# Paged attention with half of each batch's value pages fetched by SyncE, and new work at three stage boundaries

**Trace summary.** The page is one execution under the profiler, slowest core; times in us unless marked ns, Lnnn a source line. Parts: engine busy times, 40 slices in busy tenths (PEclk is TensorE's granted clock), DMA queues, the critical chain, the costliest instruction groups (busy, mean ns, idle before and its releaser), DMA issues. The chain is left out here.

```text
span 1729.9 us, 33897 instructions
## 1 busy us (share of the span) xinstructions
PE 1641.0 (95%) x10824; PEld 1410.6 (82%) x10824; DVE 1119.4 (65%) x2951; ACT 957.1 (55%) x2413; POOL 387.6 (22%) x371
## 2 busy tenths in 40 slices
PE   2897999999999899999959999999999999799999
PEld 2886888888888788888849999999999999677775
DVE  8404444554446557777758989999998999634442
ACT  3223233232332256666649999999999999612210
POOL 1000000000000156656532232233233233122210
PEclk9998999999999999999979999999999999899999
DMA  7631022201210433443579989989989999385401
GB/s 233 202 116 45 24 67 67 67 17 49 67 61 25 149 119 108 129 132 103 158 238 303 305 284 302 305 284 299 308 287 296 306 297 289 96 266 141 127 3 49
DMA packets 239259, 290.63 MB, mean 168 GB/s; under 512 B 18634, under 2 KB 182890, under 8 KB 239210
## 3 DMA queue, kind: packets, MB, share of 16 engines
q1 hardware_dynamic: 220778, 222.89, 40.9%
q0 software_dynamic: 18432, 67.12, 11.7%
HBM read 237.43 MB, written 50.41 MB: 166 GB/s over the span
## 5 line engine op out<-in xcount | busy, mean ns | idle before, releaser
L1517 PE MATMUL p_val<-probs_t,vals 128*128 128x128 f32 x2048 | 275.3, 278 | 1.6 <-DMA vals<-in_v_pages,rows_now 0.6
L1517 PEld LDWEIGHTS p_val<-probs_t,vals 128*128 128x128 f32 x2048 | 250.4, 193 | 9.2 <-ACT x_res L1382 8.0
L1447 DVE CUSTOM_DVE_ANT_0 probs<-p_score,mask 128x544 f32<-128x544 f32 x256 | 184.4, 720 | 45.9 <-issue 41.7
L1350 ACT ACTIVATE probs<-probs,low 128x544 f32<-128x544 f32 x256 | 190.5, 744 | 13.5 <-DVE low L1447 13.4
L450 PE MATMUL p_score<-wo_hi,q_hi 128*128 128x288 f32 (+1 forms) x512 | 174.2, 340 | 11.0 <-DVE wo_lo L1435 10.2
L1025 POOL TENSOR_TENSOR w_lo<-w_raw,w_hi 128x512 fp32r<-128x512 f32 x44 | 57.6, 1314 | 566.9 <-DVE w_hi L1063 550.8
L1435 DVE TENSOR_TENSOR wo_lo<-keys,wo_hi 128x544 fp32r<-128x544 f32 x256 | 183.7, 718 | 0.0
L1345 ACT ACTIVATE wo_hi<-keys 128x544 fp32r<-128x544 f32 x256 | 165.8, 648 | 15.2 <-PE p_score L452 14.5
L1496 PE MATMUL p_turn<-cst,probs 128*128 128x128 f32 x1024 | 157.3, 276 | 9.2 <-ACT probs_t L1358 5.6
L450 PE MATMUL p_tile<-w_hi,y_hi 128*128 128x512 f32 x384 | 159.1, 414 | 4.6 <-PEq L463 2.4
L452 PE MATMUL p_tile<-w_hi,y_lo 128*128 128x512 f32 x384 | 152.1, 396 | 0.0
(11 more groups left out here) (204 smaller groups left out, 3592.0 us busy)
## 6 DMA issues: line engine op xcount, KB each, us to landing
keys<-in_k_pages SPq DMA_DIRECT2D x512, 128.0 KB, 4.3
qk_new<-stage SPq DMA_DIRECT2D x80, 256.0 KB, 2.3
x_res<-qk_new SPq DMA_DIRECT2D x32, 512.0 KB, 5.5
o_new<-x_res SPq DMA_DIRECT2D x32, 512.0 KB, 3.5
w_raw<-in_w_vkq_t SPq DMA_DIRECT2D x12, 1024.0 KB, 5.6
w_raw<-in_w_qkv_t SPq DMA_DIRECT2D x10, 1024.0 KB, 8.4
toep<-kpad SPq DMA_DIRECT2D x32, 256.0 KB, 4.4
w_raw<-in_w_dense_t SPq DMA_DIRECT2D x8, 1024.0 KB, 5.5
```

Of the source, the lines that this page charges most:

```text
L1350: nc.scalar.activation(probs[:, i % 8, :], probs[:, i % 8, :], ACT.Exp, bias=low[:, i % 4:i % 4 + 1], scale=-1.0, accum_out=total[:, i % 4 ...
L1447: v.tensor_tensor_reduce(out=probs[:, i % 8, :], in0=score_at(i % 2, slice(0, KEYS)), in1=mask[:, i // HK, :], scale=1.0, scalar=3e38, op0 ...
L1517: mm = pe.matmul(p_val[:, h, half * P:(half + 1) * P], vals[:, slot, c, k * D:(k + 1) * D], probs_t[:, i % 2, c, :], start=(c == 0 and hal ...
```

**Starting point.**

| what | value |
|---|---|
| time, median of 3 runs | 1729.88 us (1727.39 to 1731.41) |
| the profiled execution: its own time, its span | 1731.97 us, 1729.9 us |
| busy share of the span: PE, PEld, DVE, ACT, POOL | 95%, 82%, 65%, 55%, 22% |
| projection to q, k, v ends on PE (last turn) | 876.3 us |
| paged attention on PE, first to last product | 886.5 to 1502.4 us |
| output projection on PE, from its first product | 1511.8 us |
| ffn on PE | 1699.2 to 1726.6 us |
| DMA queue of SP: packets, MB, share of 16 engines | 220778, 222.89 MB, 40.9% |
| DMA queue of POOL's indirect transfers | 18432, 67.12 MB, 11.7% |

**Reference program.**

```python
def _L0_cond2_ref(x, Wq, Wk, Wv, Wo, q_norm_w, k_norm_w, k_cache, v_cache, block_table, cache_seqlens):
    q = jnp.einsum('bsd,ed->bse', x, Wq).reshape(bsz, seqlen, HQ, D)      # k, v alike
    ...                                                                  # rmsnorm and rope of q and k
    kc = k_cache[block_table].reshape(bsz, L, HK, D)
    vc = v_cache[block_table].reshape(bsz, L, HK, D)
    k_all = jnp.concatenate([kc, k], axis=1)
    v_all = jnp.concatenate([vc, v], axis=1)
    ...
    scores = jnp.einsum('bqhd,bkhd->bhqk', q, k_all) * SCALE
    scores = jnp.where(valid[:, None, None, :], scores, -1e+30)
    probs = jax.nn.softmax(scores, axis=-1)
    o = jnp.einsum('bhqk,bkhd->bqhd', probs, v_all)
    return jnp.einsum('bse,de->bsd', o.reshape(bsz, seqlen, HQ * D), Wo)

x = x + _L0_attn_ref(_L0_cond_ref(x, ...), ...)        # two earlier stages, not touched by the diff
x = x + _L0_ffn_ref(_L0_cond2_ref(x, ...), ...)        # ffn: x W^T + bias + a LoRA term
```

**Modification.** Four things are changed. (1) Value pages: SP fetches 8 of a batch's 16 value pages, each as a transfer of 32 rows of 4 KB at a page number read from the table, and POOL issues two indirect transfers in place of four. (2) From the projection to the attention: the queries and new keys of batch 0 are loaded while the projection's last stores are still being issued, and the cache lengths are loaded and cast there too. (3) From the attention to the output projection: the first half of the first head is split in four pieces, with a wait on each piece, in place of one. (4) The ffn: its weights and the output projection's result are split into high and low parts, and each product is three fp32r passes in place of one float32 product.

```diff
@@ cached_qkv, sync (last body)
+                    if last and i == TT + 3:
+                        sp.wait_ge(x_kept, 16)
+                        sp.wait_ge(stored[0], 16 * ((m - 1) * PAIR // 4 + TT // 4 + 1))
+                        tables.load_new(sp, 0, x_res[:, 0, :], tables.keys_0, tables.kq_in_0, qk)
@@ cached_attention
-        VALS = 16 * (NPP // 4)
+        BY_SP = 2
+        VALS = 16 * (NPP // 4 - BY_SP)
+        PAGES_IN = 16 * 4 * BY_SP
@@ cached_attention, sync
-                    if not (first and slot == 0):
-                        numbers = tables.page_numbers(nc, b)
+                    numbers = tables.page_numbers(nc, b)
                     if not first:
                         sp.wait_ge(k_lo_ready, (b - 1) * HK)
-                    mine = qk[bass.ds(b, 1), :, :].rearrange("o d n -> (o d) n")
-                    sp.dma_start(queries[:, slot, :], mine[:, KW:KW + HQ * S]).then_inc(done, 16)
-                    sp.dma_start(keys[slot][:, NPP, :, :].rearrange("p h s -> p (h s)"), mine[:, 0:KW]).then_inc(done, 16)
-                    if first and slot == 0:
-                        sp.dma_start(len_i[:, :], io["cache_len"].partition_broadcast(P)).then_inc(len_in, 16)
-                    else:
+                    if not (first and slot == 0):
+                        tables.load_new(sp, b, queries[:, slot, :], keys[slot], done, qk)
                         tables.load_keys(sp, numbers, range(NPP), keys[slot], done, k_pages)
                     row = sp.snap(b * S)
+                    if not first:
+                        sp.wait_ge(val_done, (b - 1) * HK)
+                    for j in range(4 * BY_SP):
+                        sp.dma_start(vals[j % 4 * PSIZE:(j % 4 + 1) * PSIZE, slot, j // 4, :],
+                                     v_pages[bass.ds(numbers[j], 1), :, :].rearrange("o t n -> (o t) n")).then_inc(vals_paged[slot], 16)
                     if not first:
                         store(m - 1, slot)
@@ cached_attention, gpsimd
-                    for n in range(NPP // 4):
+                    for n in range(BY_SP, NPP // 4):
                         gather(vals[:, slot, n, :], rows_now[:, slot, n:n + 1], v_flat, vals_gathered[slot])
@@ output_ffn, scalar (vector alike, with first_lo)
+                        if start and hf == 0:
+                            for g in range(G):
+                                at = slice(g * S, (g + 1) * S)
+                                nc.scalar.activation(o_hi[:, halves[0], at], o_raw[0][:, halves[0], at], ACT.Copy).then_inc(first_hi, 1)
+                            continue
@@ output_ffn, scalar, after the last head's weights
+            act.wait_ge(ffn_ready, 1)
+            act.wait_ge(out_done, OT * (HK - 1))
+            nc.scalar.activation(w_hi[:, 0, :, :], w_ffn[:, :, :], ACT.Copy).then_inc(ffn_hi_ready, 1)
+            for i in range(OT):
+                if i % EC == 0:
+                    act.wait_ge(out_done, OT * (HK - 1) + i + EC)
+                act.wait_ge(out_added, OT * (HK - 1) + i + 1)
+                nc.scalar.activation(y_part(o_hi, i), y3[:, i % EC, tokens[i // EC]], ACT.Copy).then_inc(y_hi_ready, 1)
@@ output_ffn, tensor
+                if i % EC == 0:
+                    pe.wait_ge(y_lo_ready, EC * (i // EC + 1))
                 for c in range(EC):
-                    mm = pe.matmul(p_out[:, i % 4, :], w_ffn[:, c, i % EC * P:(i % EC + 1) * P],
-                                   y3[:, c, tokens[i // EC]], start=(c == 0), stop=(c == EC - 1))
+                    to = slice(i % EC * P, (i % EC + 1) * P)
+                    mm = three_pass(pe, p_out[:, i % 4, :], w_hi[:, 0, c, to], w_lo[:, 0, c, to],
+                                    y_part(o_hi, i // EC * EC + c), y_part(o_lo, i // EC * EC + c), c == 0, c == EC - 1)
```

More of the change, by code:

```diff
@@ L837, in __init__ @@
         self.pages_f = sb("pages_f", [P, B * NPP])
+        self.len_i = sb("len4_i", [P, B], I32)
+        self.len_f = sb("len4_f", [P, B])
         self.rows = sb("rows", [P, B, NPP // 4], I32)
@@ L843, in __init__ @@
         self.table_in = sem("table_in")
+        self.len_ready = sem("len_ready")
         self.pages_ready = sem("pages_ready")
@@ L859, in load_keys, with load_new @@
                          k_pages[bass.ds(numbers[j], 1), :, :].rearrange("o d n -> (o d) n")).then_inc(done, 16)
+    def load_new(self, sp, b, queries, keys, done, qk):
+        mine = qk[bass.ds(b, 1), :, :].rearrange("o d n -> (o d) n")
+        sp.dma_start(queries, mine[:, HK * S:(HK + HQ) * S]).then_inc(done, 16)
+        sp.dma_start(keys[:, NPP, :, :].rearrange("p h s -> p (h s)"), mine[:, 0:HK * S]).then_inc(done, 16)
     def make_rows(self, v, cst):
-        v.wait_ge(self.table_in, 16)
+        v.wait_ge(self.table_in, 32)
+        v.tensor_copy(self.len_f[:, :], self.len_i[:, :]).then_inc(self.len_ready, 1)
         v.tensor_scalar(self.pages[:, :], self.pages[:, :], 0, PAGES - 1, ALU.max, ALU.min).then_inc(self.pages_ready, 1)
@@ L932, in _ @@
             sp.dma_start(tables.pages[:, :], io["block_table"].partition_broadcast(P)).then_inc(tables.table_in, 16)
+            sp.dma_start(tables.len_i[:, :], io["cache_len"].partition_broadcast(P)).then_inc(tables.table_in, 16)
             for bq in range(4):
@@ L1178, in cached_attention @@
         sem = lambda name: ctx.enter_context(nc.semaphore(name))
-        KW = HK * S
         NEW = 4
@@ L1188, in cached_attention @@
         rows, rows_now = tables.rows, tables.rows_now
-        len_i = sb("len4_i", [P, B], I32)
-        len_f = sb("len4_f", [P, B])
         mask = sb("mask", [P, 2, KEYS])
@@ L1204, in cached_attention @@
         ident = cst[:, C_ID:C_ID + P]
-        len_in = sem("len4_in")
         kq_in = (tables.kq_in_0, sem("kq_in1"))
@@ L1209, in cached_attention @@
         vals_gathered = [sem(f"vals_gathered{i}") for i in range(2)]
-        len_ready = sem("len_ready")
+        vals_paged = [sem(f"vals_paged{i}") for i in range(2)]
+        carrier_ready = sem("carrier_ready")
+        len_f = tables.len_f
         rows_placed = tables.rows_placed
@@ L1301, in hold_wait @@
                 nc.gpsimd.tensor_tensor(pool_carrier[:, n:n + 1], one, one, ALU.mult)
-            pool.wait_ge(len_ready, 1)
+            pool.wait_ge(carrier_ready, 1)
             def body(m, first):
@@ L1416, in _ @@
         def _(v):
[L1417 to L1420, removed]
+            v.memset(pool_carrier[:, :], 1.0).then_inc(carrier_ready, 1)
+            v.wait_ge(tables.len_ready, 1)
             def make_mask(m, slot):
@@ L1510, in values @@
                     pe.wait_ge(vals_gathered[slot], VALS * m + VALS)
+                    pe.wait_ge(vals_paged[slot], PAGES_IN * m + PAGES_IN)
                     pe.wait_ge(v_new_in[slot], 16 * m + 16)
@@ L1566, in output_ffn @@
         x_back = sem("x_back")
+        first_hi = sem("o5_first_hi")
+        first_lo = sem("o5_first_lo")
         o_hi_ready = sem("o5_hi_ready")
@@ L1575, in output_ffn @@
         ffn_ready = sem("ffn_ready")
+        ffn_hi_ready = sem("ffn_hi_ready")
+        ffn_lo_ready = sem("ffn_lo_ready")
+        y_hi_ready = sem("y3_hi_ready")
+        y_lo_ready = sem("y3_lo_ready")
         ffn_done = sem("ffn_done")
@@ L1583, in output_ffn @@
         halves = [slice(0, B // 2), slice(B // 2, B)]
+        y_part = lambda o, i: o[:, halves[i // EC], :].rearrange("p b n -> p (b n)")[:, i % EC * E:(i % EC + 1) * E]
         tokens = [slice(0, HALF), slice(HALF, TOK)]
@@ L1608, in body @@
                     sp.dma_start(w_raw[:, slot, :, :], w_o[:, bass.ds(wr, G), :]).then_inc(w_in[slot], 16)
-                    sp.wait_ge(o_lo_ready, 2 * k + 2)
+                    sp.wait_ge(o_lo_ready, 2 * k + 1)
                     sp.dma_start(o_raw[slot][:, :, :], o_all[:, :, bass.ds(oc, P)]).then_inc(o_in[slot], 16)
@@ L1657, in split_o, with split_y @@
             def split_o(k, slot, hf):
-                v.wait_ge(o_hi_ready, 2 * k + hf + 1)
+                v.wait_ge(o_hi_ready, 2 * k + hf)
                 v.tensor_tensor(o_lo[:, halves[hf], :], o_raw[slot][:, halves[hf], :], o_hi[:, halves[hf], :].bitcast(F32),
                                 ALU.subtract).then_inc(o_lo_ready, 1)
+            def split_y(i):
+                v.wait_ge(y_hi_ready, i + 1)
+                v.tensor_tensor(y_part(o_lo, i), y3[:, i % EC, tokens[i // EC]], y_part(o_hi, i).bitcast(F32),
+                                ALU.subtract).then_inc(y_lo_ready, 1)
             def body(m, first, last):
@@ L1671, in body @@
                             v.tensor_tensor(at, at, p_out[:, i % 4, :], ALU.add).then_inc(out_added, 1)
+                        if last and slot == 1:
+                            if i < EC:
+                                v.wait_ge(ffn_hi_ready, 1)
+                                v.tensor_tensor(w_lo[:, 0, i, :], w_ffn[:, i, :], w_hi[:, 0, i, :].bitcast(F32), ALU.subtract).then_inc(ffn_lo_ready, 1)
+                            else:
```

(22 more changed lines are left out.)

**Effect.** The edit cost 1.9% of the run time.

The changed kernel takes 1763.59 us (median; 1757.56 to 1767.83) against 1730.09 us before, a ratio of 1.019 (95% interval 1.017 to 1.021): 33.5 us slower. The profiled execution spans 1767.0 us, 37.1 us more than before.

What follows compares the result with a forecast made beforehand. The prediction took TensorE to bound the paged attention, busy 433.69 of 440 us. Edge gains of 3.5 + 3.0 + 4.7 = 11 us took 1729.9 to 1718.7; it predicted 1718.5 us, range 1710 to 1727.

Steps and rivals of the forecast that it cites:

- The point that failed: Paged attention: TensorE is the bound, so moving value page fetches to SP with the same bytes counts for nothing.
- The bound named for the other side: Attention: SP's issues stretch to about 1 us, 2 us behind per batch, 60 us, about 1778 us; chance of slower 0.08.
- the 0.53 us foretold: Attention, SP: each of eight added issues per batch takes 0.53 us, 4.2 us of an 18.8 us batch; SP has room.
- The gains at the three stage boundaries: Attention's start, output stage's start and ffn: 3.5 + 3.0 + 4.7 = 11 us gained.
- The attention's start: Batch 0's queries and new keys loaded earlier, so ScalarE starts 4 us sooner; 3.5 us gained, between 0 and 6.
- ScalarE's wait of 4.9 us for the key pages of the second batch: Attention's start: batch 1 waits 4.9 us more, until 906.81, for key pages, with eight value pages issued ahead of them.
- The output stage's start: 8.7 us idle before the first product; ScalarE's split and DVE's subtraction, about 4.2 us, shrink to a quarter: 3 us gained.
- The ffn: 32 float32 products taking 27.6 us become 96 fp32r passes, 0.24 us apart, taking 22.8 us: 4.7 us gained.
- The added splits: Ffn: the added splits of ScalarE and DVE fit beside TensorE's work; no cost counted.

**Why the prediction was wrong.**

The main cause of the 33.5 us is that each of SP's value page transfers writes its 32 rows into one half of the 128 partitions. With the same bytes, packets and issues, and the rows written to every fourth partition of all 128, the kernel took 1726.7 us instead of 1763.6; written to every second partition of one half, it took 1765.7 us. It is the reach of a transfer that counts, not whether its rows are neighbours. The Trainium skill (SBUF — State Buffer, Door 1: The DMA port swizzle) states that partitions 0 to 63 reach the same 8 of 16 DMA ports as 0 to 31 and that bit 6 of the partition number chooses between two sets of ports. The times here agree with it; the ports themselves are not seen in a trace.

The point that failed: "who fetches the value pages is off the path there, and the bytes stay the same, so I count nothing for it". TensorE did bound the attention before, but in its middle the DMA engines were 0.93 busy beside it, and what mattered was engine time, not bytes. A batch took TensorE 18.8 us, of which 0.93, 17.4 us, was DMA time. The change added 83 us of it over the span (910 to 993 us, by the shares of the two queues), 2.6 us for each of 32 batches. The sum of 20.0 us no longer fits into 18.8, and batches then followed each other 20.1 us apart (the mean of 29 steps between the issues of their queries), with a DMA share of 1.00.

Two more kernels come near the same sum: with the page transfers issued so that successive ones write different halves, 58 us were added, which makes 19.2 us a batch, and it measured 19.5; with every second partition of one half 76 us were added, 19.8, and it measured 20.2. Where the added DMA time was small (19 us with all values fetched by POOL and only 64 bytes of each row by SP's eight transfers, 16 us with SP's rows cut into 1 KB pieces over all 128 partitions), the sum stays under 18.8 and the middle of the attention ran at TensorE's pace. So the 7% that the DMA engines had left, 1.3 us a batch, was the budget, and half the value bytes at 1.6 times their cost (165 us against 101) went beyond it. These sums are taken from the runs that they explain, and the time of a transfer holds waiting where the engines are full, so they show which limit was met; they could not have told the size of the loss ahead of the run.

How it reached TensorE: in a batch in the middle of the attention, the key pages landed 8.7 us after the last issue, where 4.3 us was the usual time before. SP had also come to issue them later, since the issue of the queries in front of them had stretched: 64 us for 31 batches, where it had been 12 us for 32. ScalarE stood in front of the key pages nine times for 38.0 us, and TensorE idled 35.3 us behind ScalarE in place of 5.6, with 6.1 us more at the first values. That is 35.8 of the 45.7 us by which the attention grew. The rest is in the products: the same 5248 of them kept TensorE busy 615.2 us instead of 605.1, at a mean granted clock of 0.96 instead of 0.99. The clock fell after the gaps (0.72 over 10 us after one of them); that it accounts for all of the 10.1 us was not tested by a run.

The bound named for the other side, SP falling 2 us behind in each batch to 1778 us, came near the measured time, but the added issues were not the cause. With SP's eight issues and its wait kept, but 64 bytes of a row in place of 4 KB and the values fetched by POOL, the kernel took 1729.6 us, 5.8 us more than with the value pages back on POOL. An added issue took about 0.47 us, near the 0.53 us foretold and not 1 us. What stretched was the issue of the queries, and that came with the full DMA engines: with every fourth partition it took 0.35 us at most, though SP's work was the same; with every second partition of one half it stretched less than half as much in all (30 us) and the kernel was as slow. SP's delay was thus one of the ways by which the full engines reached TensorE.

The gains at the three stage boundaries were foretold at 11.2 us and were 8.2 us in the trace with the value pages back on POOL (1721.7 against 1729.9), and about 6 to 7 us in the medians:

- The attention's start: 3.5 foretold, 2.8 measured. The first score came 3.4 us earlier, but the first values did not, and the wait for them grew from 0.6 to 4.1 us. What was foretold to take some of the gain back, ScalarE's wait of 4.9 us for the key pages of the second batch, was gone instead. In the changed kernel the wait for the values grew to 6.7 us, and the first product with values came at 898.65 instead of 895.84. SP now issues eight value pages, after reading their numbers, ahead of the new values (886.2 instead of 881.2), which is the likely reason; the half of the partitions is not, as with every fourth partition it came at 898.07.
- The output stage's start: 3.0 foretold, 2.9 measured (8.74 to 5.85 us of idling). The mechanism was right, but 1.4 us went back at once, because DVE's copies were held by a load that it waits for until 1519.45.
- The ffn: 4.7 foretold, 4.0 measured. The products take 22.1 us instead of 27.5 (22.8 foretold, from passes that start 0.24 us apart; it is 0.23 here). The added splits were to fit beside TensorE's work, but a gap of 1.4 us now stands in front of the products, and its cause is open.

**What to carry to other kernels.**

Before moving traffic from one queue to another, read the DMA share of the steady middle of that stage (over the whole stage it was 0.89 here, in the middle 0.93) and cost the new transfers in engine time, not in bytes: at 0.93 there are only 7% to give. Let a transfer of few rows reach both halves of the 128 partitions (every fourth partition, or rows cut into 128 pieces). This puts the tokens in another order, which the products have to follow; the runs here changed the transfer alone, so what the whole costs is not measured. To alternate successive transfers between the halves keeps the order, and won back about half of the loss. When a start is moved ahead, look at which load the stage waits for next: here the values gave back what the queries had gained.

**What the runs showed of the hardware.**

- 33.57 MB in transfers of 128 KB cost 165 us of all 16 engines' time when each went to 32 adjacent partitions (49.4% of 1767.0 us against 40.9% of 1729.9), and 97 us when each went to every fourth partition (46.5% of 1725.8 us against 41.0% of 1721.7 with no value page on that queue). Where the engines are full, as with the 165 us, the time of a transfer holds waiting as well.
- Engine time is lost by everybody: the indirect transfers, half as many as before, took 120 us (6.8% of 1767.0) where half of the old ones had taken 101.
- The same adjacent transfers in another order, one half of the partitions and then the other, took 1747.1 us (ratio 1.008 to the kernel before) instead of 1763.6 (1.019).
- A transfer of 32 rows took SP longer to issue when the partitions were not adjacent: eight took about 5.0 us with every fourth partition, and 3.6 to 4.0 us with adjacent ones.
- Cutting rows of 4 KB into pieces of 1 KB cost 117 us for the same bytes (47.7% of 1724.4 us less 41.0% of 1721.7), in place of 97.
